# A product kernel whose 64 x 64 products are cut into two parts on four column tiles of TensorE

### Which function is being tuned?

```python
# x: (2048, 64, 128) float32
iu, ju = np.triu_indices(64, k=1)
gram = jnp.einsum('bfd,bgd->bfg', x, x)
return gram[:, iu, ju]
```

### Which lines change?

Each product is now two products with 32 columns of weights: features 0 to 31 against all 64, and features 32 to 63 against features 32 to 63 only. The four results (two parts, two batches) lie in four column tiles, at partitions 0, 32, 64 and 96. The quarter of each product below the diagonal block is no longer computed; VectorE sets the PSUM tile to zero once at the start. TensorE alternates one unit of transposes with one unit of products, a unit behind. The five warm-up matmuls on zeros are gone.

```diff
-            def step(turn, k0):
-                for k in range(k0, k0 + STEP):
-                    transpose_unit(turn, k)
-                for k in range(k0 - 1, k0 + STEP - 1):
-                    gram_unit(turn, k)
...
                 for m in range(PAIRS):
                     for h in range(2):
                         xb = xt_sb[:, k % XTS, (2 * m + h) * F:(2 * m + h + 1) * F]
-                        last = nc.tensor.matmul(gram_ps[h * F:(h + 1) * F, k % GS, :, m], xb, xb,
-                                                start=True, stop=True)
+                        for i0 in range(0, F, QF):
+                            p0 = h * F + i0
+                            last = nc.tensor.matmul(gram_ps[p0:p0 + QF, k % GS, i0:F, m], xb[:, i0:i0 + QF],
+                                                    xb[:, i0:F], start=True, stop=True)
                 last.then_inc(grams, 1)
...
-            pe.wait_ge(zeroed, 1)
-            for n in range(WARM):
-                nc.tensor.matmul(gram_ps[:, 0, 0:P // PAIRS, :], zeros[:, :], zeros[:, :], start=True, stop=True)
...
-            transpose_unit(0, 1)
-            gram_unit(0, 0)
             with pe.Fori(0, PTURNS - 1) as turn:
-                for k0 in range(STEP, STEP + PBODY, STEP):
-                    step(turn, k0)
-            for k0 in range(STEP, PBODY, STEP):
-                step(PTURNS - 1, k0)
+                for k in range(1, PBODY + 1):
+                    transpose_unit(turn, k)
+                    gram_unit(turn, k - 1)
+            for k in range(1, PBODY):
+                transpose_unit(PTURNS - 1, k)
+                gram_unit(PTURNS - 1, k - 1)
             gram_unit(PTURNS - 1, PBODY - 1)
...
-            nc.vector.memset(zeros[:, :], 0.0).then_inc(zeroed, 1)
-            dve.sem_inc(evicted, GS)
+
+            nc.vector.memset(gram_ps[:, :, :, :], 0.0).then_inc(evicted, GS)
```

More of the change, by code:

```diff
@@ L34, in build @@
     PBODY = 2 * GU
-    STEP = TS // 2
     PTURNS = UNITS // PBODY
-    WARM = 5
+    QF = F // 2
+    assert QF == 32
     assert BODY % XS == BODY % XTS == PBODY % XS == PBODY % XTS == PBODY % GS == 2 * PBODY % TS == 0
-    assert PBODY % STEP == 0
     assert UNITS == TURNS * BODY == PTURNS * PBODY
@@ L80, in build @@
         ident = sb("ident", [P, P])
-        zeros = sb("zeros", [P, P])
         xt_ps = ctx.enter_context(nc.psum_tensor("xt_ps", [P, TS, FPP, HP], fp32))
@@ L86, in build @@
         ident_ready = sem("ident_ready")
-        zeroed = sem("zeroed")
         padded = sem("padded")
```

### What does the profiler show before the change?

How to read it: one execution, slowest core, us unless ns; L and a number is a source line. 1 busy time by engine, 2 the same in 40 slices (tenths; PEclk the granted TensorE clock), 3 DMA queues, 4 the chain that set the end, 5 groups by cost and what they waited for, 6 DMA issues and landing times.

```text
span 231.6 us, 14918 instructions
## 1 busy us (share of the span) xinstructions
PE 210.1 (91%) x6154; PEld 199.6 (86%) x6154; DVE 159.0 (69%) x179; ACT 171.4 (74%) x236; POOL 173.1 (75%) x499
## 2 busy tenths in 40 slices
PE   6677899999999999999999999999999999999700
PEld 5676899999999999999999999999999999999700
DVE  0127477788786767677787767676778767666992
ACT  0563379696978877796969787787959597777882
POOL 1000077898979797989979797979889796979980
PEclk9999999999999999999999999999999999999975
DMA  6999689999999999999999999999999999998075
GB/s 173 405 413 377 205 285 348 361 378 390 391 417 413 415 413 413 414 407 416 413 408 397 416 409 413 409 416 413 411 373 375 418 389 415 366 404 231 6 200 156
DMA packets 22878, 83.80 MB, mean 362 GB/s; under 512 B 3152, under 2 KB 3856, under 8 KB 22864
## 3 DMA queue, kind: packets, MB, share of 16 engines
q1 hardware_dynamic: 19184, 69.06, 76.9%
q0 software_dynamic: 3584, 14.45, 17.6%
q10 hardware_dynamic: 96, 0.13, 0.2%
HBM read 67.11 MB, written 16.52 MB: 361 GB/s over the span
## 4 chain that ended last, share of the span: by engine, by line
PE 82%; DMA 8%; ACT 4%; issue 3%; SPq 1%; ACTq 0%
PE gram_ps L222 52%; PE xt_ps L204 31%; DMA x_sb<-x 8%; ACT lower L139 3%; ACT upper L139 1%; ACT xt_sb L260 0%; SPq L178 0%; SPq L174 0%; SPq L173 0%; ACTq L132 0%; SPq L177 0%; ACTq L269 0%; ACTq L257 0%
## 5 line engine op out<-in xcount | busy, mean ns | idle before, releaser
L260 ACT COPY xt_sb<-xt_ps 128x1024 f32<-128x1024 f32 x128 | 123.5, 1016 | 48.4 <-issue 36.3
L222 PE MATMUL gram_ps<-xt_sb 128*64 128x64 f32 x4096 | 134.9, 224 | 3.5 <-issue 3.5
L222 PEld LDWEIGHTS gram_ps<-xt_sb 128*64 128x64 f32 x4096 | 125.7, 138 | 8.1 <-issue 3.8
L308 DVE COPY gram_sb<-gram_ps 128x512 f32<-128x512 f32 x128 | 82.0, 676 | 61.8 <-PE gram_ps L222 61.8
L139 POOL COPY upper<-square 128x216 f32<-128x216 f32 (+7 forms) x197 | 91.5, 464 | 30.0 <-DVE square L318 28.7
L204 PE MATMUL xt_ps<-ident,x_sb 64*128 64x64 f32 x2048 | 80.9, 228 | 3.9 <-DMA x_sb<-x 3.7
L204 PEld LDWEIGHTS xt_ps<-ident,x_sb 64*128 64x128 f32 x2048 | 71.7, 141 | 9.6 <-issue 5.1
L318 DVE STREAM_TRANSPOSE square<-gram_sb 128x2048 f32<-128x2048 f32 x32 | 74.0, 2311 | 5.0 <-ACT upper L139 2.3
L139 POOL COPY lower<-square 128x124 f32<-128x124 f32 (+3 forms) x240 | 69.7, 290 | 3.7
L139 ACT COPY upper<-square 128x252 f32<-128x252 f32 (+4 forms) x75 | 44.0, 587 | 1.1
L120 POOL DMA_DIRECT2D out<-upper x28 | 15.0, 540 | 18.2 <-ACT upper L139 18.2
(11 more groups left out here) (3 smaller groups left out, 0.3 us busy)
## 6 DMA issues: line engine op xcount, KB each, us to landing
x_sb<-x SPq DMA_DIRECT2D x127, 512.0 KB, 8.9
out<-upper POOLq DMA_DIRECT2D x28, 380.0 KB, 6.1
out<-lower POOLq DMA_DIRECT2D x28, 124.0 KB, 7.3
out<-upper SPq DMA_DIRECT2D x2, 380.0 KB, 3.9
out<-upper SPq DMA_DIRECT2D x4, 190.0 KB, 2.6
x_sb<-x SPq DMA_DIRECT2D x2, 256.0 KB, 3.0
out<-lower SPq DMA_DIRECT2D x2, 124.0 KB, 3.7
out<-lower SPq DMA_DIRECT2D x2, 62.0 KB, 2.0
```

Of the source, the lines that this page charges most:

```text
L222: last = nc.tensor.matmul(gram_ps[h * F:(h + 1) * F, k % GS, :, m], xb, xb, start=True, stop=True)
L260: nc.scalar.copy(dst, xt_ps[:, b:b + 2, :, :].rearrange("d h t c -> d h c t")).then_inc(moved, 2)
L308: nc.vector.tensor_copy(gram_sb[:, g % 2, :, m:m + PAIRS], gram_ps[:, k % GS, :, :]).then_inc(evicted, 1)
```

### How long did it take before?

| | before |
|---|---|
| median of 3 runs | 233.23 us (232.59 to 233.61) |
| the profiled execution, its span | 233.38 us, 231.6 us |
| TensorE matmul busy | 210.1 us (91%), 6154 instructions |
| VectorE, ScalarE, GpSimd busy | 159.0, 171.4, 173.1 us |
| mean DMA rate over the span | 362 GB/s, 83.80 MB |
| chain that ended last | PE 82%, DMA 8%, ACT 4%, issue 3% |

### What was predicted before the run?

The prediction took TensorE to set the period, with DMA close behind: 3.16 + 0.58 + 0.25 = 4.0 us a period, and 64 x 4.0 + 31 = about 286 us. It predicted 285 us, between 238 and 325.

### Did it help?

The kernel now needs 9.3% more time.

| | before | after |
|---|---|---|
| median | 233.42 us (232.59 to 235.03, 4 runs) | 255.57 us (254.05 to 256.56, 4 runs) |
| the profiled execution, its span | 233.38 us, 231.6 us | 256.56 us, 254.8 us |

The ratio is 1.0934, with a 95% interval from 1.0852 to 1.1016: slower by 22 us, where 52 us were forecast.

A forecast was written before the change was run, and what follows sets the result against it.

The forecast's parts named there:

- TensorE sets the period: Middle of the run: TensorE, busy 50.00 of 50 us, sets the 3.16 us period of two units; DMA is close behind.
- The extra changes cost 0.25 us in a period of two units: TensorE, alternating every unit: two more changes between transposes and products add about 0.25 us to each period.
- The products grow from 2.02 to 2.6 us in a period: Products on TensorE: four tiles overlap not much better than two, so a period's products take 0.58 us more.
- The other 31 us: Time outside the 64 periods: start, early stalls and the tail of packing and stores, counted unchanged at 31 us.
- The missing warm-up costs little: Start of the kernel: dropping the warm-up matmuls costs little, since the first transposes wait for input anyway.
- The way to the other side: Products: four tiles truly overlap, below 1.5 us a period, DMA limits, about 228 us; chance of faster 0.18.
- the largest term: Products on TensorE: the 0.58 us more that the prediction added to each period of two units.

### Why was the prediction wrong in its size, and right in its direction?

**The measured outcome.** The changed kernel takes 255.57 us against 233.42 (ratio 1.0934, 1.0852 to 1.1016). There are two causes. TensorE changes between transposes and products every unit (16 batches) in the place of every two: that costs 0.27 to 0.29 us in each of the 64 periods of two units, 17 to 18 us, of which the products, 0.10 us shorter in a period on four tiles, give back 6. And its doubled instructions open gaps where code is new and where its loop turns, some 12 us of the 23.2 us between the two profiled spans. Each half was run alone: alternating whole products took 247.1 us (1.0565), the two parts on four tiles in the old order took 248.3 us (1.0633). The two don't add up to the whole of 22 us (they would to 28): the shorter products give their 6 us back in the changed kernel, while in the run of the four tiles alone nine waits for loads, 0.62 to 0.92 us each, took as much again.

**TensorE sets the period: right.** In the middle of the changed kernel TensorE is busy 48.71 of 50 us, and DMA falls from 411 to 380 GB/s.

**The extra changes cost 0.25 us in a period of two units: right.** The kernel before with nothing but the new order takes 1.727 us for a unit in the place of 1.583, so 0.29 us for two; on four tiles the new order takes 3.33 us for two units and the old one 3.07, so 0.27 us. The trace shows it at the seam: within a block of products of the changed kernel matmuls start 14 ns apart, but the first transpose follows the last product by about 0.15 us. The Trainium skill, "TensorEngine Tiling (Array Packing)", section Tiling Modes, says that a change of tiling mode drains TensorE, without a figure; these 0.15 us agree with it.

**The products grow from 2.02 to 2.6 us in a period: wrong, and this is the term that failed.** The prediction took the tiles to overlap no better than two tiles had, so that time would go by columns streamed in sequence. They do overlap: the 64 matmuls of a unit start 14 ns apart where 32 of them started 29.5 ns apart. For one tile that is a start every 56 ns (4 x 14) on four tiles and every 59 ns (2 x 29.5) on two: each tile kept its own pace, and twice as many ran side by side. With four tiles in the old order the products of a period took 1.92 us in the place of 2.02, and two units 3.07 us in the place of 3.17. The pace is that of the tiles that get all the 64-column parts: when long and short parts were dealt evenly to the four tiles, the same block of 64 matmuls fell from 1.09 to 0.91 us. Counting 0.58 us more in each of 64 periods, where 0.10 us less was measured, put some 43 us too much into the sum.

**The other 31 us stay as they are: wrong, in the other direction.** The prediction counted the doubled instructions only as work. Against the kernel before, the products of unit 13 of 128 begin 5.3 us later (about 1.1 us of that is the longer unit, 2 us more idle time in gaps, 5.6 against 3.5, and much of the rest matmuls at half rate), and the six units from 119 to 125 take 4.7 us longer. There the trace has gaps of up to 2.8 us that it puts down to "issue", idle time that nothing in the profile explains, and matmuls at half rate behind some of them; the queue for instructions moved 10 packets of 16 KB (0.16 MB) where it had moved 6. That this is code reached for the first time was tried at the end in both directions: without the separate code for the last turn there were 5 packets, the gap at the end was gone and those six units took 10.4 us in the place of 14.5 (the whole run gained only 1.5 us, with overlapping intervals); one turn more written out in the kernel before, with the work unchanged, gave 9 packets, new gaps of up to 2.0 us and 237.9 us in the place of 233.3 (ratio 1.0194, 1.0119 to 1.0268). At the start the place of the gaps shows it: they come about 125 matmuls apart, nearly the 128 that one packet of the loop holds, and with ten warm-up records put in front the first gap came ten matmuls earlier in the work. Not every new packet costs so much: the last turn of the kernel before is written out too, and shows no issue gap of 0.2 us or more. What decides that was not tried. The Trainium skill, "Runtime: NRT & Kernel Launch", section Instruction fetch mechanics, says that code comes in blocks of 16 KiB and that the cost of crossing into a new block is mostly hidden. The packets agree with the first; the last turn of the kernel before agrees with the second, and the gaps at the start and in the runs with 9 and 10 packets differ from it.

**The loop's turn** costs 0.36 to 0.41 us every eight units with doubled matmuls in either order, and mostly 0.04 us with whole products. It stayed when the code behind the loop was taken away. Why it shows only with the denser matmuls was not tried, and stays open.

**The missing warm-up costs little: right.** With it put back the changed kernel took 256.3 us.

**The way to the other side**, four tiles that truly overlap, came true as to the tiles, but not as to the price of 228 us: the even deal of long and short parts, which gets more of that overlap, still took 248.2 us in its one run, with waits for ScalarE and for late loads in the place of much of the gain. The prediction had tied this way to a faster kernel; it did not reckon with overlapping tiles and a slower kernel.

So the sum was 286 - 256 = 30 us too long: 64 periods of 4.0 us where 3.33 us were measured are 43 us too many, all of it the products; outside the ordinary periods 254.8 - 64 x 3.33 = 42 us of the span were measured where about 30 were counted, 12 us too few. The direction was not earned by the largest term, which had the wrong sign. Without it the sum would have been 64 x 3.41 + 31 = 249 us, still slower, for the extra changes alone; the gaps of the doubled instructions, which the prediction left out, were in the measured time besides.

### What carries over to other kernels?

When small matmuls go to separate column tiles, read the distance between their starts, not their durations, and ask which tile gets the most columns: that tile sets the pace. Count how often TensorE changes between forms of tiling, and what the row of the change costs, before interleaving more finely. And count instructions as code: code is brought in while the kernel runs, and a kernel bound by TensorE can pay for it, here in the first pass of its loop and, in the runs with 9 and 10 packets of code, in turns that are written out behind the loop.

### What was not expected of the hardware?

Three more packets of 16 KB of TensorE code cost the kernel before 4.6 us with the same work. After an issue gap of 2.80 us in the changed kernel, the granted clock was 0.54 in the next 2 us, which is close to the lower of its two levels (1.2 of 2.4 GHz), and a block of products took 1.93 us in the place of 1.09: a gap can cost more than its own length.

```profile
235.00:237.00 2.00, 2.00 (x76) 1.88 (x71) 1.67 (x2) 1.53 (x2) 2.00 (x7) 0.54 0.03 8
```

This is the stretch from 235 to 237 us of the changed kernel, with the clock before the last two columns (DMA share and GB/s).
